# Vision-transformer block on eight cores: fourteen filler products in place of thirty-one ahead of and inside the first patch embedding

## The chip, the cores and the metric

The kernel runs on one Trainium2 chip, on 8 cores. Each core takes 16 of the 128 images and runs the same program; the cores exchange nothing. The metric is the device time of the slowest core, in microseconds (us), lower is better. One core has five engines that work side by side and signal each other by semaphores: TensorE (PE; its weight loads are a row of their own, PEld), VectorE (DVE), ScalarE (ACT), GpSimd (POOL) and SyncE (SP), which here only issues transfers (DMAs).

## The reference

All is float32, and the result is `h` for 128 images of 17 tokens with 192 channels.

```python
patches = conv(x, conv_w, stride 16) + conv_b        # 4x4 patches of 16x16x3
h = concat([cls_tok, patches + pos_table[ids]], 1)    # (128, 17, 192)
# a Mamba-like mixer on layernorm(h)
xz = layernorm(h) @ W_in                              # 192 -> 2 * 384
x_inner, z = split(xz, 2)
x_conv = silu(conv1d(x_inner, conv_w, 4 taps, 384 -> 384) + conv_b)
B, C = split(x_conv @ W_x, 2)                         # 16 states each
delta = softplus(x_conv @ W_dt + b_dt)
# scan over the 17 tokens: h_t = exp(delta*A) h_(t-1) + delta*x*B,  y_t = h_t . C
y = (ys + D * x_conv) * silu(z)
h = h + layernorm(y @ W_out) * gamma + beta
# an FFN with weights rounded to -1, 0, 1 and activations to 8 bits
h = h + bitlinear(silu(gate) * up)
```

## The kernel before

The 16 images of a core are two groups of eight (group 0 and 1). The patches of one group are 128 columns (8 images by 16 patches), so that one embedding is a product of 768 values per patch with 192 channels, made in six steps of 128 (`KP`), each a float32 product that the trace shows as two records. `half` is three such steps: `emb(0, 0)` makes the first three of group 0 from the transfer `in0`, `emb(0, 1)` makes the other three from the transfer `in1` and then one product with the position table (`kind_hot`, 17 rows). `emb(1, 0)` makes all six of group 1 from the transfer `x1` (its weights are in `in0` and `in1`), and its position product.

After an embedding comes its layer norm: DVE takes the moments from PSUM (`first_moments`, line 777), POOL the root (`root_x`, line 497), DVE normalises (`normalise`, line 785), PE turns the result (`turnx`, lines 1050 and 1052), ACT copies it (`normal_T`). Then PE makes `xin(0)` (line 1062) with the weights `wi`, ACT copies it (line 607), and PE makes the convolution of group 0 (`conv`, line 1087): twelve steps of one output block and one tap, each six records, 72 in all, which wait for the transfers `tap1`, `tap2`, `tap0`, `tap3` as they come to them. After the last one and ACT's silu (line 619) comes `dt(0, 0)` (line 1099), with the weights `wdx` (transfer `dtx`); from it come delta, the decays on ACT and the scans on DVE (30 units, line 865), which POOL weighs with C, PE sums (line 1165), and out of which the output product, the second norm and the FFN follow. POOL makes `spread_d` (line 520) ahead of its first root as soon as `in1` is there.

Transfers: SP issues all 13 loads at the start in the order `SP_ORDER` (in0, in1, x1, wi, tap2, tap1, tap0, tap3, raw1, dtx, raw2, wo, rows), line 449, one issue behind the other on one queue. ACT issues `kinds`.

The order of each engine's work is written out by hand in `PE_BEFORE`, `DVE_BEFORE`, `ACT_BEFORE` and `POOL_BEFORE`: for a unit number of the scans, what the engine does ahead of it. In `PE_BEFORE` an entry is (name, i, j, bank). PE takes its list strictly in order. `("warm", n, 0, bank)` is n filler products of 128x128 ones with ones, whose result nobody reads; `("zero", t, n, bank)` is n products with zeros into the sum of tile t. An entry with n = 0 issues no product. In unit 0 stand 13 + 18 fillers ahead of `emb(0, 0)`:

```python
def warm(n, _, b):
    for _ in range(n):
        pe.matmul(bank(b, P), ones[:], ones[:], start=True, stop=True)
...
for k in range(half * h, half if g == 0 and h == 0 else KP):
    if k == half:
        pe.wait_ge(S["in1_loaded"], 16)
```

The fillers wait only for `ones_set`, DVE's first instruction. `emb(0, 0)` waits for `in0`; `emb(0, 1)` for `in1`.

Of the kernel before, what the change touches and what calls it, by code (L numbers as in the profile page):

```python
# [116 lines left out]
def left_after_pairs(k):  # L117
# [10 lines left out]

SP_ORDER = ['in0', 'in1', 'x1', 'wi', 'tap2', 'tap1', 'tap0', 'tap3', 'raw1', 'dtx', 'raw2', 'wo', 'rows']
PE_BEFORE = {  # L130
    0: [("warm", 13, 0, 7), ("warm", 18, 0, 1), ("warm", 0, 0, 7), ("emb", 0, 0, 0), ("emb", 0, 1, 0),
        ("emb", 1, 0, 5), ("turnx", 0, 0, 4), ("turnx", 1, 0, 0), ("xin", 0, 0, 3), ("turnx", 2, 0, 6),
        ("conv", 0, 0, 3), ("conv", 0, 1, 3), ("warm", 0, 0, 7), ("conv", 0, 2, 3), ("conv", 0, 3, 0),
        ("conv", 0, 4, 0), ("conv", 0, 5, 0), ("conv", 0, 6, 3), ("w", 0, 0, 2)],
    1: [("conv", 0, 7, 0), ("conv", 0, 8, 5), ("conv", 0, 9, 5), ("conv", 0, 10, 5), ("conv", 0, 11, 5),
        ("warm", 0, 0, 1), ("dt", 0, 0, 3), ("bc", 0, 0, 1), ("xin", 1, 0, 5), ("dt", 0, 1, 3), ("warm", 0, 0, 7),
        ("dt", 0, 2, 6), ("w", 1, 0, 2)],
    2: [("dterm", 0, 0, 7), ("zero", 0, 0, 7), ("selB", 0, 0, 4), ("selC", 0, 0, 0), ("conv", 1, 0, 1),
        ("zero", 0, 0, 7), ("conv", 1, 1, 1), ("conv", 1, 2, 1), ("conv", 1, 3, 1), ("w", 2, 0, 6)],
    3: [("conv", 1, 4, 1), ("conv", 1, 5, 1), ("w", 3, 0, 5)],  # L140
    4: [("zero", 0, 0, 7), ("conv", 1, 6, 1), ("w", 4, 0, 5)],
# [1190 lines left out]
```

## Time and profile before

| | us |
|---|---|
| median of 3 runs | 106.73 (106.62 to 106.82) |
| the profiled execution's own time | 106.86 |
| its span, slowest core (7) | 105.1 |
| spans of the eight cores | 103.9 to 105.1 |
| mean granted clock of TensorE | 1.000; cores 5 and 7: 0.984 |
| PE busy | 97.2 (92% of the span) |
| DVE, ACT, POOL busy | 67.2, 64.4, 57.9 |

The span runs from a core's first to its last instruction; the execution's own time has 1.7 us more, which lie around it. Times in the trace are us from the start of the core's span. "Clock" in the trace is the share of TensorE's full clock that the chip granted. Records of products overlap: the busy time of one is longer than the step from one start to the next, and the ends are modelled, so steps are taken from starts.

### The profile page before, as it was taken

The page shows a single profiled execution, that of the slowest core. Times are in us where ns is not written, and L with a number is a line of the kernel's source. Part 1 is how long each engine was busy: PE and PEld are TensorE (multiplying, and loading weights), DVE is VectorE, ACT ScalarE, POOL GpSimd, SP SyncE. Part 2 cuts the span into 40 slices and gives each one's busy share as a digit, 9 for nine tenths or more (in the row PEclk, how much of TensorE's full clock was granted, in tenths as well). Part 3 has the DMA queues.
Part 4 walks back from the last instruction along what each step waited for, and adds up shares of the span by engine and source line. Part 5 has one row for each costly group of instructions (what it writes and reads, how often), then busy time and mean ns, then how long its engine had stood idle before and what let it go on. Part 6 is the DMA issues. An engine that isn't in the chain of part 4 may idle for free.

```text
span 105.1 us, 1993 instructions; the slowest of 8 cores (103.9 to 105.1 us)
## 1 busy us (share of the span) xinstructions
PE 97.2 (92%) x638; PEld 82.9 (79%) x638; DVE 67.2 (64%) x162; ACT 64.4 (61%) x168; POOL 57.9 (55%) x77
## 2 busy tenths in 40 slices
PE   5999987999799999999997999999999997787974
PEld 5999866999799999999763567856867697576863
DVE  1020331000048999999899987999989997883970
ACT  4001113404699999999999999997575212556540
POOL 6204421000000099999966999979999994226600
PEclk9999998599999999999999999999999999999999
DMA  1989999998500540000598200000000000000011
GB/s 10 289 218 264 299 339 316 344 315 303 201 19 9 112 163 0 0 6 4 97 182 192 111 0 6 0 0 0 0 0 0 0 3 0 0 0 9 0 30 50
DMA packets 3276, 10.23 MB, mean 97 GB/s; under 512 B 417, under 2 KB 1233, under 8 KB 3138
## 3 DMA queue, kind: packets, MB, share of 16 engines
q1 hardware_dynamic: 3248, 10.07, 33.5%
q8 instruction: 5, 0.08, 0.3%
q10 hardware_dynamic: 18, 0.03, 0.2%
q14 instruction: 5, 0.04, 0.1%
HBM read 9.68 MB, written 0.44 MB: 96 GB/s over the span
## 4 chain that ended last, share of the span: by engine, by line
PE 80%; DVE 11%; ACT 4%; issue 2%; POOL 1%; DVEq 0%; ACTq 0%
PE ps L1087 17%; PE ps L1165 14%; PE ps L1197 13%; PE ps L1020 10%; PE ps L1062 6%; PE ps L1099 4%; PE ps L1037 4%; PE ps L1211 2%; PE ps L1144 2%; DVE sm L987 2%; DVE rings L865 2%; PE ps L1110 1%; PE ps L1228 1%; PE ps L1040 1%; PE ps L1131 1%
## 5 line engine op out<-in xcount | busy, mean ns | idle before, releaser
L534 POOL TENSOR_TENSOR rings<-rings,Cs 128x408 f32<-128x408 f32 (+2 forms) x30 | 32.0, 1076 | 23.4 <-DVE rings L865 23.2
L865 DVE TENSOR_TENSOR_SCAN rings<-dec,ps 128x408 f32<-128x408 f32 (+2 forms) x30 | 30.7, 1050 | 1.2 <-PE ps L1165 0.4
L659 ACT ACTIVATE dec<-dlt,A 128x96 f32<-128x96 f32 (+1 forms) x96 | 28.9, 392 | 0.2 <-ACT cw L638 0.2
L1165 PE MATMUL ps<-rings,ident 128*128 128x255 f32 (+3 forms) x88 | 19.2, 368 | 0.0
L1165 PEld LDWEIGHTS ps<-rings,ident 128*128 128x128 f32 x88 | 15.5, 189 | 4.1 <-issue 1.6
L1087 PE MATMUL ps<-xinT,cw 128*128 128x128 f32 (+2 forms) x144 | 18.2, 289 | 0.2 <-ACT xinT L607 0.2
L1087 PEld LDWEIGHTS ps<-xinT,cw 128*128 128x128 f32 x144 | 17.7, 204 | 0.6 <-ACT xinT L607 0.6
L1197 PE MATMUL ps<-cw 85*128 85x425 f32 (+1 forms) x36 | 15.7, 548 | 1.0 <-DVE rings L865 1.0
L1020 PE MATMUL ps<-ones 128*128 128x128 f32 x118 | 15.4, 293 | 1.1 <-DVE ones L746 1.1
L1020 PEld LDWEIGHTS ps<-ones 128*128 128x128 f32 x118 | 15.1, 208 | 1.3 <-DVE ones L746 1.1
L791 DVE TENSOR_SCALAR xinT<-ps,head 128x136 f32<-128x136 f32 x6 | 1.9, 350 | 13.3 <-PE ps L1099 13.2
L1197 PEld LDWEIGHTS ps<-cw 85*128 85x128 f32 x36 | 6.5, 190 | 4.6 <-issue 4.2
L577 ACT ACT_TABLE_LOAD x6 | 7.7, 1283 | 1.4 <-PEq L1326 1.3
L540 POOL TENSOR_TENSOR rings<-rings 128x204 f32<-128x204 f32 (+1 forms) x12 | 7.9, 662 | 0.9
L855 DVE TENSOR_TENSOR ps<-ps,u 128x408 f32<-128x408 f32 x12 | 6.9, 579 | 0.5
L493 POOL TENSOR_TENSOR sm<-sm,mhalf 85x1 f32<-85x1 f32 (+1 forms) x9 | 5.0, 559 | 4.0 <-DVE sm L769 3.7
L1062 PE MATMUL ps<-xnT,wi 96*128 96x136 f32 x48 | 6.2, 282 | 0.8 <-ACT xnT L603 0.8
L1062 PEld LDWEIGHTS ps<-xnT,wi 96*128 96x128 f32 x48 | 5.8, 190 | 1.0 <-issue 1.0
L619 ACT ACTIVATE xc<-ps,head 128x136 f32<-128x136 f32 x6 | 2.0, 372 | 6.4 <-PE ps L1087 6.4
L1099 PE MATMUL ps<-xc,wdx 128*128 128x136 f32 x36 | 4.9, 286 | 0.6 <-ACT xc L619 0.6
L1099 PEld LDWEIGHTS ps<-xc,wdx 128*128 128x128 f32 x36 | 4.4, 190 | 0.9 <-issue 0.9
L520 POOL TENSOR_SCALAR diag_d<-ident,head 128x128 f32<-128x128 f32 x3 | 1.8, 605 | 5.8 <-DMA head<-first 5.8
(123 smaller groups left out, 118.9 us busy)
## 6 DMA issues: line engine op xcount, KB each, us to landing
cw<-conv_w SPq DMA_DIRECT2D x4, 576.0 KB, 13.4
Cs<-c_rows SPq DMA_DIRECT2D x2, 680.0 KB, 8.1
raw<-f_in SPq DMA_DIRECT2D x1, 1024.0 KB, 17.4
wdx<-w_dtx SPq DMA_DIRECT2D x1, 720.0 KB, 19.0
Cs<-c_rows SPq DMA_DIRECT2D x1, 612.0 KB, 4.8
wi<-w_in SPq DMA_DIRECT2D x1, 576.0 KB, 11.2
row<-rows SPq DMA_DIRECT2D x1, 544.0 KB, 20.1
head<-first SPq DMA_DIRECT2D x1, 525.5 KB, 7.8
```

Of the source, the lines that this page charges most:

```text
L534: product = pool.tensor_tensor(h, h, flat(Cs[t][:, s0:s0 + ns, :]), ALU.mult)
L540: pool.tensor_tensor(a, a, h[:, left * M[t]:], ALU.add).then_inc(S["pC_ready"], 1)
L577: act.preload_act_table_set(table)
L659: last = act.activation(to, src, ACT.Exp, scale=A[:, c, s:s + 1])
L855: dve.tensor_tensor(chunks(w, ns), chunks(bank(b, n), ns), u[:, c:c + 1, TCOL[t]].to_broadcast([P, ns, M[t]]), ALU.mult).then_inc(S["w_rea ...
L865: dve.tensor_tensor_scan(ring[k % RING][:, 0:n], flat(dec[g][:, c, TILES_OF[g].index(t), s0:s0 + ns, :]), w, 0.0, ALU.mult, ALU.add).then_ ...
L1020: pe.matmul(bank(b, P), ones[:], ones[:], start=True, stop=True)
L1062: last = pe.matmul(bank(b, N[g], P, m * N[g]), wi[:, c, first_col + m * P:first_col + (m + 1) * P], xnT[:, c, COLS[g]], start=(c == 0), st ...
L1087: last = pe.matmul(to, cw[:, tap, c, m * P:(m + 1) * P], src, start=(starts and c == 0), stop=(ends and c == IC - 1))
L1099: last = pe.matmul(bank(b, N[g], P, j * N[g]), wdx[:, c, m * P:(m + 1) * P], xc[:, c, COLS[g]], start=(c == 0), stop=(c == IC - 1))
L1165: last = pe.matmul(bank(b, nc_ * M[t], P, cs[0] * M[t]), ident[:], h[:, :, r * M[t]:(r + 1) * M[t]], start=False, stop=(end and r == left ...
L1197: pe.matmul(bank(b, ns * M[t]), uT[t][0:M[t], c * P:(c + 1) * P], wide_b[t][0:M[t], s0:s0 + ns, :], start=True, stop=True).then_inc(ready_ ...
```

## The change

The 13 + 18 fillers ahead of `emb(0, 0)` become 9, and 5 fillers are put between `emb(0, 0)` and `emb(0, 1)`: 14 in place of 31. An entry `("zero", 0, 0, 7)`, which issues no product, stands three entries later in unit 2. The other entries of unit 0 are the same and in the same order; the lists of DVE, ACT and POOL, and `SP_ORDER`, are as before.

```diff
 PE_BEFORE = {
-    0: [("warm", 13, 0, 7), ("warm", 18, 0, 1), ("warm", 0, 0, 7), ("emb", 0, 0, 0), ("emb", 0, 1, 0),
-        ("emb", 1, 0, 5), ("turnx", 0, 0, 4), ("turnx", 1, 0, 0), ("xin", 0, 0, 3), ("turnx", 2, 0, 6),
-        ("conv", 0, 0, 3), ("conv", 0, 1, 3), ("warm", 0, 0, 7), ("conv", 0, 2, 3), ("conv", 0, 3, 0),
-        ("conv", 0, 4, 0), ("conv", 0, 5, 0), ("conv", 0, 6, 3), ("w", 0, 0, 2)],
+    0: [("warm", 9, 0, 7), ("emb", 0, 0, 0), ("warm", 5, 0, 7), ("emb", 0, 1, 0), ("emb", 1, 0, 5),
+        ("turnx", 0, 0, 4), ("turnx", 1, 0, 0), ("xin", 0, 0, 3), ("turnx", 2, 0, 6), ("conv", 0, 0, 3),
+        ("conv", 0, 1, 3), ("warm", 0, 0, 7), ("conv", 0, 2, 3), ("conv", 0, 3, 0), ("conv", 0, 4, 0),
+        ("conv", 0, 5, 0), ("conv", 0, 6, 3), ("w", 0, 0, 2)],
...
-    2: [("dterm", 0, 0, 7), ("zero", 0, 0, 7), ("selB", 0, 0, 4), ("selC", 0, 0, 0), ("conv", 1, 0, 1),
+    2: [("dterm", 0, 0, 7), ("selB", 0, 0, 4), ("selC", 0, 0, 0), ("conv", 1, 0, 1), ("zero", 0, 0, 7),
         ("zero", 0, 0, 7), ("conv", 1, 1, 1), ("conv", 1, 2, 1), ("conv", 1, 3, 1), ("w", 2, 0, 6)],
```

## Rows read from the trace of the kernel before

**Rows 1.** The page's busy times, slowest core

```profile
PE 97.2 (92%) x638; PEld 82.9 (79%) x638; DVE 67.2 (64%) x162; ACT 64.4 (61%) x168; POOL 57.9 (55%) x77
```

**Rows 2.** Span and mean granted clock of three cores

```profile
core 4: 103.9 us, clock 1.000
core 5: 105.0 us, clock 0.984
core 7: 105.1 us, clock 0.984
```

**Rows 3.** Timeline, core 7: start, us, engine, line, operation, count, idle before

```profile
1.11 8.60 PE L1020 MATMUL ps<-ones 128*128 128x128 f32 x62 [1.11 <-DVE ones L746]
...
9.54 1.14 PE L1037 MATMUL ps<-rings 128*128 128x192 f32 x6
...
10.52 1.14 PE L1037 MATMUL ps<-head 128*128 128x192 f32 x6
10.99 0.56 POOL L497 TENSOR_TENSOR sx<-sx,mhalf 1x1 f32<-1x1 f32 x1
...
11.59 0.59 PE L1040 MATMUL ps<-kind_hot 17*128 17x192 f32 x2
11.59 0.37 DVE L785 TENSOR_SCALAR xn<-kind_hot,sx 1x192 f32<-1x192 f32 x1 [5.29 <-POOL sx L497]
...
12.11 1.24 PE L1037 MATMUL ps<-rings,xp 128*128 128x192 f32 x6
...
18.52 9.62 PE L1087 MATMUL ps<-xinT,cw 128*128 128x136 f32 x72 [0.22 <-ACT xinT L607]
...
28.70 0.93 PE L1099 MATMUL ps<-xc,wdx 128*128 128x136 f32 x6 [0.56 <-ACT xc L619]
```

**Rows 4.** Timeline of PE, core 7, cut at 4.6 us: the first 18 filler records

```profile
1.11 3.69 PE L1020 MATMUL ps<-ones 128*128 128x128 f32 x18 [1.11 <-DVE ones L746]
```

**Rows 5.** Timeline, core 7: when SP issued five loads (four in one row)

```profile
0.80 0.42 SPq L449 DMA_DIRECT2D rings<-first  x1
...
1.28 0.41 SPq L449 DMA_DIRECT2D head<-first  x1
...
1.72 0.42 SPq L449 DMA_DIRECT2D xp<-x  x1
...
2.93 3.33 SPq L449 DMA_DIRECT2D cw<-conv_w  x4
...
6.97 0.56 SPq L449 DMA_DIRECT2D wdx<-w_dtx  x1
```

**Rows 6.** DMA issues, core 7: KB, us from issue to landing (cw: the third, tap0)

```profile
wdx<-w_dtx SPq DMA_DIRECT2D x1, 720.0 KB, 19.0
...
head<-first SPq DMA_DIRECT2D x1, 525.5 KB, 7.8
rings<-first SPq DMA_DIRECT2D x1, 480.0 KB, 5.1
xp<-x SPq DMA_DIRECT2D x1, 384.0 KB, 9.6
...
cw<-conv_w SPq DMA_DIRECT2D x1, 576.0 KB, 14.1
```

**Rows 7.** Windows, core 7: PE, PEld, DVE, ACT, POOL busy, then granted clock

```profile
15.00:16.00 1.00, 0.47 (x4) 0.19 (x3) 0.44 (x2) 0.73 (x3) 0.45 (x1) 1.00 1.04 355
...
18.00:19.00 1.00, 0.78 (x4) 0.51 (x3) 0.00 (x0) 0.98 (x2) 0.00 (x0) 0.50 0.99 337
```

**Rows 8.** Core 4: timeline of ACT and PE, and the landing of x1

```profile
8.07 0.24 ACT L585 ACTIVATE A<-head 128x48 f32<-128x48 f32 x1 [5.44 <-DMA head<-first]
...
18.83 8.34 PE L1087 MATMUL ps<-xinT,cw 128*128 128x136 f32 x72 [0.42 <-ACT xinT L607]
27.73 0.93 PE L1099 MATMUL ps<-xc,wdx 128*128 128x136 f32 x6 [0.56 <-ACT xc L619]
...
xp<-x SPq DMA_DIRECT2D x1, 384.0 KB, 8.7
```

## The prediction, made before the changed kernel was run

> **What bounds the kernel now.** I read the page first. PE is busy 92% of the span [rows 1], so the question is which of its work is on the path. The page's chain of waits, followed in order of time on core 7, starts with the fillers and then stays with PE: fillers, the two embeddings, their transposes, xin, the convolution, dt. The timeline gives the places [rows 3]: fillers from 1.11, first half of embedding 0 at 9.54, its second half at 10.52, its position product at 11.59, embedding 1 at 12.11, the convolution at 18.52, dt at 28.70. From there to the end of the span it is 105.1 - 28.7 = 76.4 us. On core 4 the same stretch is 103.9 - 27.73 = 76.2 [rows 2, 8]. So what comes after dt has a fixed length on two cores that reach dt 0.97 us apart, and the time of the kernel is decided by when dt starts.
>
> Next, the DMA rows against that: what do the fillers hold back? Issue plus landing time gives for core 7 [rows 5, 6]: in0 at 0.80 + 5.1 = 5.9, in1 at 1.28 + 7.8 = 9.08, x1 at 1.72 + 9.6 = 11.32. The first half could run 3.6 us before it does, the second half 1.4 us before it does. On core 4, ACT's first work on in1 starts at 8.07 [rows 8], a microsecond earlier than on core 7; there in1 waits longer for PE.
>
> Last, the clock. Core 4 has clock 1.000; cores 5 and 7 have 0.984 [rows 2], and they are the two slowest. The windows show why: among the transposes PE is busy 0.47 of a us, and two us later core 7's granted clock is 0.50 [rows 7], the lower of its two levels (1.2 GHz); a mean of 0.984 over 105.1 us is 3.4 us of that level. The other six cores have 1.000. The convolution takes 28.70 - 18.52 = 10.18 to dt on core 7, and 27.73 - 18.83 = 8.90 on core 4 [rows 3, 8]: the half clock cost 1.28 us.
>
> **The change part by part.** What is added or removed is filler only; the products of the computation, their order, all transfers and the other engines' lists stay. The moved "zero" entry has a count of 0 and issues nothing: 0 us.
>
> (1) Nine fillers. They are 18 records and end by 1.11 + 3.69 = 4.80 [rows 4], 1.1 us before in0 lands at 5.9. In these records lies the rise of the array's pace: 18 records take 3.69 us, the other 44 of the 62 take (9.71 - 4.80) = 4.91, or 0.112 each against about 0.2 [rows 3, 4]. The rise is inside the first nine on core 7, so it is kept. A core on which it would come later loses no more than the half pace of the next step, which is (2), and has slack there.
>
> (2) The first half. It starts at about 5.95 and takes 0.98 (9.54 to 10.52, rows 3): 6.93. Five fillers are 10 records of 0.112: 8.05. All of this lies under the wait for in1 at 9.08; slack 1.0 us. At half pace both would take 4.2 in place of 2.1 and end at 10.15, 1.1 us too late: that is the upper bound of this step on core 7. I take 0, since the rise is seen at nine fillers.
>
> (3) The second half. It starts at 9.11 with in1, takes 1.07 (10.52 to 11.59), and its position product 0.52 (11.59 to 12.11) [rows 3]: embedding 0 is done at 10.70, 1.41 us earlier than before.
>
> (4) Embedding 1. PE could start it at 10.70, but x1 lands at 11.32: start 11.35, against 12.11. The gain is cut from 1.41 to 0.76 here. On core 4: in1 at 8.05, embedding 0 done at 9.65, x1 at about 1.72 + 8.7 = 10.4, start 10.45. Embedding 1 and all to the convolution took 18.52 - 12.11 = 6.41 on core 7, and I keep it.
>
> (5) Does anything else hold the transposes? DVE takes its list in order: the statistics of embedding 0 stand behind the class token's normalisation, which stands behind POOL's root at 10.99 to 11.55 and ends at 11.96 [rows 3]; POOL's start hangs on in1, which doesn't move. So the statistics start at 11.98 at best, and moments, aggregate, root and normalisation, four steps of 0.37 to 0.56 each with their gaps (about 1.7 us), end near 13.7. PE is with embedding 1 until 11.35 + 1.96 + 0.5 = 13.9 or so. The cover is thin, 0.2 us, but it holds: 0 us, bound +0.2 us if it doesn't.
>
> (6) The convolution: 11.35 + 6.41 = 17.76 on core 7. It needs tap0 for its 13th record, 12 x 8.34/72 = 1.39 later, at 19.15; the third of the four tap loads is issued two thirds of the way into their common row, at 4.6, and lands at 4.6 + 14.1 = 18.7 [rows 5, 6]. It holds by 0.4. Core 4 would start at 16.86 and want tap0 at 18.25; its x1 took 0.9 us less to land than core 7's [rows 6, 8], which puts tap0 near 17.8. Bounds: 0 to +0.5 us; I take 0. tap3 is wanted after 36 records, at 17.76 + 4.17 = 21.9. From tap0's landing to wdx's it is 7.3 us, in which tap3, raw1 and wdx land (576 + 1024 + 720 KB); tap3's share of that is 1.8, an estimate of 20.5.
>
> (7) dt: 17.76 + 8.90 = 26.66 at full clock. Its weights land at 6.97 + 19.0 = 25.97 [rows 5, 6]: 0.7 us to spare, so dt can't gain more than another 0.7 on this core whatever the fillers do.
>
> The sum for core 7: 26.66 + 76.4 = 103.1 (gain 0.76 from the fillers and 1.28 from a clock that stays up). For core 4: 10.45 + 6.41 + 8.90 + 76.2 = 102.0. If one of the seven cores with early loads has the half-clock stretch, it comes to 102.0 + 1.28 = 103.3. Two of eight had it before, and the shape of the quiet stretch between embedding and convolution is the same after the change, so that one of the seven has it is likelier than not. The two ways to be slowest give 103.1 and 103.3; I take 103.2. The execution's own time is 106.86 - 105.14 = 1.72 more: 104.9. The median of the runs is 0.13 under that execution: 104.8.
>
> **Rivals.** (A) is the above: 103.9 to 105.3 as a time; the lower end is that of eight cores near core 4's 102.0 + 1.72 = 103.7, the upper end is 0.5 us for a tap. What speaks for it: every step from 9.11 on is the same work at measured lengths. Chance 0.62.
>
> (B) A half-clock stretch falls on the core that is also last with its loads: 11.35 + 6.41 + 10.18 + 76.4 = 104.3, or 106.0 as a time, 105.9 on the scale of the median. That is what core 7 had in the trace. Chance 0.21.
>
> (C) The change does nothing measurable, since a later thing sets the scans' start. For it speaks only that raw2, wo and rows, behind wdx in the queue, land after 26 us; against it the equal 76 us behind dt on two cores. 106.7. Chance 0.06.
>
> (D) Slower: the fillers were what kept the clock up. After the change PE has two holes, 4.8 to 5.9 and 8.05 to 9.08, and a third one of 0.65 before embedding 1, and idle time of about that size lay ahead of core 7's half clock [rows 7]. If the clock falls ahead of embedding 1, its 12 records take 1.96 us more, and if it falls again before the convolution, 1.28 more: 103.1 + 1.96 + 1.28 = 106.3 in span, 108.1 as a time. One such fall alone gives 105.0 or 106.8, no change; it needs both to decide. Against it: full 128-row products and fillers stand on both sides of each hole, where the stretch before the known fall has products of 1 and 17 rows besides its idle time. Chance 0.11, of which 0.03 end as no change.
>
> The Trainium skill ("TensorE: Matmul & The Clock Gate", the section on HAM oscillation) warns of this very shape: a stream of products cut up by waits for transfers goes back to the half clock at each wait, and it advises to wait first and then compute in one piece. By that rule the time would be that of (D), 108.1; the trace agrees in part, since core 7 was at half clock after such a stretch and core 4, whose products take the same steps, was not.
>
> **How the numbers follow.** A measurement of this kernel can tell about 0.2% from no change. Faster: A, B and 0.01 of C: 0.84; same: 0.04 of C and the mild part of D: 0.07; slower: the rest of D and 0.01 of C: 0.09. The likeliest is A with 104.8. The range holds A and B: 103.9 to 106.1, which leaves out some 0.17, and takes in the bounds of steps 2, 5 and 6. A's own range is 103.9 to 105.3.
>
> **What the profile after would show.** Fillers: 18 records from 1.11, ended before 5.2 on all cores; first half right at in0 (5.5 to 6.1), ten filler records at 0.112 behind it, second half within 0.05 us of in1; embedding 1 at x1's landing, not at the end of embedding 0 (11.3 on a core as late as 7, 10.0 to 10.5 on the others); convolution 6.4 later, with no idle time at its 13th record; dt at 25.4 to 26.7; 76.0 to 76.4 from dt to the end. The granted clock between 4 and 14 us is 1.00 throughout; a 0.50 there is rival D, one at 14 to 20 on the last core rival B. The prediction is wrong if embedding 1 is not released by x1, if the products between in1 and the convolution step at half pace, or if the 76 us behind dt grow because something there had waited for loads.

## The result: 1.1% faster in the comparison, and a time that scatters

| | before | changed |
|---|---|---|
| median of all runs | 106.73 us (20 runs, 106.31 to 106.93) | 106.37 us (20 runs, 104.87 to 111.57) |
| ratio of the runs compared | | 0.9895, 95% interval 0.987 to 0.9921 |
| the same on a second chip | 106.87 us (17 runs, 106.52 to 107.07) | 106.52 us (12 runs, 105.44 to 107.32), 0.9955 (0.9927 to 0.9982) |
| profiled execution, span by core | 103.9 to 105.1 | 101.7 to 103.5 |
| its own time | 106.86 | 105.19 |

The ratio leaves out runs more than 1.5% above the fastest of the same kernel; for the changed kernel these are half of the 20, and they belong to it, as the experiments show, so the median of all runs, 0.34% lower, stands beside it. By the first figure the time is 105.6, inside the range and 0.8 us over the predicted 104.8; by the second it is over the range's top.

The profiled execution is near the sum: 103.5 in span where 103.2 was predicted. But it gets there in another way. The page of the changed kernel (busy times) and the spans with mean granted clock:

```profile
PE 94.6 (91%) x604; PEld 80.1 (77%) x604; DVE 67.1 (65%) x162; ACT 64.7 (62%) x168; POOL 57.9 (56%) x77
```

```profile
core 1: 101.7 us, clock 1.000
core 2: 102.8 us, clock 0.983
...
core 5: 103.5 us, clock 1.000
core 6: 103.3 us, clock 0.983
core 7: 102.0 us, clock 1.000
```

The slowest core, 5, has clock 1.000. Its timeline (start, us, engine, line, operation, count, idle before), beside [rows 3] and [rows 4]:

```profile
1.11 4.21 PE L1020 MATMUL ps<-ones 128*128 128x128 f32 x18 [1.11 <-DVE ones L746]
6.27 2.29 PE L1037 MATMUL ps<-rings 128*128 128x192 f32 x6 [0.96 <-DMA rings<-first]
8.35 2.12 PE L1020 MATMUL ps<-ones 128*128 128x128 f32 x10
10.31 1.14 PE L1037 MATMUL ps<-head 128*128 128x192 f32 x6
...
11.90 1.24 PE L1037 MATMUL ps<-rings,xp 128*128 128x192 f32 x6
...
18.32 8.34 PE L1087 MATMUL ps<-xinT,cw 128*128 128x136 f32 x72 [0.43 <-ACT xinT L607]
...
27.22 0.93 PE L1099 MATMUL ps<-xc,wdx 128*128 128x136 f32 x6 [0.56 <-ACT xc L619]
```

The first half takes 8.35 - 6.27 = 2.08 where it took 0.98 before, and the ten filler records 1.96 where 1.12 was expected: the array ran at half pace. The nine fillers took 4.21 against 3.69, so the rise had not come in them. Its in1 and x1 were issued at 1.26 and 1.71 (timeline of SP) and took this long to land (DMA issues):

```profile
head<-first SPq DMA_DIRECT2D x1, 525.5 KB, 8.2
xp<-x SPq DMA_DIRECT2D x1, 384.0 KB, 9.5
```

So in1 was there at 9.46, and the second half started at 10.31: 0.85 late, within the bound of 1.1 that step 2 gave. Embedding 1 then started at 11.90, 1.59 behind the second half, though x1 had landed at 11.21: it was not x1 that released it but PE's own late work, which cost 0.7 us. From there on the lengths are those of the prediction: the convolution 6.42 later, dt 8.90 later, and 103.5 - 27.2 = 76.3 to the end.

On four of the eight cores (0, 2, 3, 6) embedding 1 starts 0.12 to 0.17 behind x1, as predicted; on the other four PE is last. Core 7 (timeline, PE) has embedding 1 at 9.43, and now the convolution does wait for tap0, 0.78 us in front of its 13th record, which step 6 had put at 0 to 0.5:

```profile
15.85 1.60 PE L1087 MATMUL ps<-xinT,cw 128*128 128x136 f32 x12 [0.43 <-ACT xinT L607]
18.23 7.01 PE L1087 MATMUL ps<-xinT,cw 128*128 128x128 f32 x60 [0.78 <-DMA cw<-conv_w]
```

Core 2 has the half-clock stretch (windows; the clock is the first figure behind POOL's busy time), as core 7 had before [rows 7]:

```profile
15.00:16.00 1.00, 1.00 (x10) 0.83 (x8) 0.00 (x0) 0.13 (x1) 0.00 (x0) 0.85 1.04 322
16.00:17.00 1.00, 0.78 (x4) 0.55 (x3) 0.00 (x0) 0.98 (x2) 0.00 (x0) 0.50 1.06 343
```

Over the 20 runs, 43 of the 160 core records have a clock below 1, and in 15 of 20 runs the slowest core is one of them. Where the half clock lay in the runs that were not profiled is not shown; a mean of 0.984 has the size of the one stretch above. Cores at 0.983 or 0.984 have a median span of 103.4, those at 1.000 of 102.1. The two runs at 108.89 and 111.57 have a slowest core with clock 0.968 and 0.938.

### The profile page after: what moved, and what is told of

Its sections match the earlier page's. It is cut to its first block, busy times and chain, and to the rows that moved or that the text cites. A ratio compares the mean times of both kernels' runs of the same rounds, so it can differ in the third digit from the quotient of the medians.

```text
span 103.5 us, 1924 instructions; the slowest of 8 cores (101.7 to 103.5 us)
## 1 busy us (share of the span) xinstructions
PE 94.6 (91%) x604; PEld 80.1 (77%) x604; DVE 67.1 (65%) x162; ACT 64.7 (62%) x168; POOL 57.9 (56%) x77
## 4 chain that ended last, share of the span: by engine, by line
PE 54%; ACT 28%; DVE 8%; DMA 5%; issue 3%; POOL 1%; ACTq 0%; DVEq 0%
ACT dec L659 14%; PE ps L1197 14%; PE ps L1165 13%; PE ps L1087 8%; DMA rings<-first 5%; PE ps L1037 5%; PE ps L1020 4%; ACT L577 2%; PE ps L1211 2%; DVE sm L987 2%; PE ps L1062 2%; ACT spl L628 1%; PE ps L1228 1%; ACT f L677 1%; ACT spl L627 1%
## 5 line engine op out<-in xcount | busy, mean ns | idle before, releaser
L1087 PE MATMUL ps<-xinT,cw 128*128 128x128 f32 (+2 forms) x144 | 16.9, 277 | 0.4 <-ACT xinT L607 0.4
L1087 PEld LDWEIGHTS ps<-xinT,cw 128*128 128x128 f32 x144 | 16.5, 191 | 0.7 <-ACT xinT L607 0.7
L1020 PE MATMUL ps<-ones 128*128 128x128 f32 x84 | 13.1, 322 | 1.1 <-DVE ones L746 1.1
L1020 PEld LDWEIGHTS ps<-ones 128*128 128x128 f32 x84 | 12.8, 237 | 1.3 <-DVE ones L746 1.1
## 6 DMA issues: line engine op xcount, KB each, us to landing
cw<-conv_w SPq DMA_DIRECT2D x4, 576.0 KB, 13.8
```

The lines of the kernel that those rows point to most:

```text
L1087: last = pe.matmul(to, cw[:, tap, c, m * P:(m + 1) * P], src, start=(starts and c == 0), stop=(ends and c == IC - 1))
```

## The experiments

The theories put against each other: C, the clock's state on single cores (when it rises, whether it falls behind a hole) takes back the gain; L, the landings alone set the slowest core; P, fillers cost what PE takes for them, wherever they stand. Theory D in the first expectation is another thing than the prediction's rival D: it says that what stands behind dt has grown. All edits are to `PE_BEFORE[0]`, unless said. The times are medians of all runs of the kernel; the ratio is to the kernel before on the same chip, made like the one above. Three sets of four ran each on a chip of its own: `after_again`, `nine_only`, `no_fillers` and `after_held`; `all_ahead`, `before_held`, `thirteen` and `thirteen_held`; `nine_between_held`, `all_filled`, `x1_late` and `thirteen_held` again. Across the sets the ratios are what can be compared.

### The changed kernel again

> The changed kernel once more, beside its variants. Theory C (the clock): its runs scatter by a us or more because cores differ in when the array's pace rises and in whether they have a 3.4 us stretch at half clock; median 105.2 to 106.5, and the slowest core of the profile has either late filler records at half pace or a granted clock of 0.50 before 20 us. Theory L (the loads): the slowest core is simply the one whose x1 landed last; same median, scatter no more than that of the landings, some 0.5 us. Theory D (downstream): dt to the end would have grown past 76.4 us.

106.52 us (12 runs), ratio 0.9955. In 10 of the 12 runs the slowest core has a clock below 1. In the profile it is core 1, with both losses of theory C at once: half pace in the first half and the fillers (second half at 10.30, in1 at 8.47), and clock 0.984 with the convolution lasting to dt 28.49 - 18.70 = 9.79:

```profile
6.08 2.29 PE L1037 MATMUL ps<-rings 128*128 128x192 f32 x6 [0.76 <-DMA rings<-first]
8.16 2.30 PE L1020 MATMUL ps<-ones 128*128 128x128 f32 x10
10.30 1.14 PE L1037 MATMUL ps<-head 128*128 128x192 f32 x6
...
18.70 9.23 PE L1087 MATMUL ps<-xinT,cw 128*128 128x136 f32 x72 [0.22 <-ACT xinT L607]
28.49 0.93 PE L1099 MATMUL ps<-xc,wdx 128*128 128x136 f32 x6 [0.56 <-ACT xc L619]
```

Four of its eight cores (0, 1, 3, 5) took the first half at that pace, and on only one (core 2) did x1 release embedding 1 within 0.2 us of its landing. dt to the end is 76.2 to 76.4 on all eight, so nothing speaks for theory D.

### Without the five, and without any

```diff
-("emb", 0, 0, 0), ("warm", 5, 0, 7), ("emb", 0, 1, 0)
+("emb", 0, 0, 0), ("warm", 0, 0, 7), ("emb", 0, 1, 0)
```

> Nine fillers ahead of embedding 0, none between its halves. Theory C: the hole between first half and in1 grows from 1.0 to about 2.2 us, so that on several cores the clock is at half for second half and embedding 1 (1 to 2 us more there); slowest core 104 to 106, time 106.3 to 108, not better than before. Theory L: PE waits for in1 and x1 anyway, so the five are worth nothing: within 0.2 us of the changed kernel.

108.50 us (6 runs), ratio 1.0126 (1.0088 to 1.0163): slower than before. The timeline of core 3 of its profile, span 109.4, mean clock 0.922:

```profile
6.96 1.24 PE L1037 MATMUL ps<-rings 128*128 128x192 f32 x6 [1.87 <-DMA rings<-first]
9.44 2.29 PE L1037 MATMUL ps<-head 128*128 128x192 f32 x6 [1.24 <-DMA head<-first]
...
12.59 2.29 PE L1037 MATMUL ps<-rings,xp 128*128 128x192 f32 x6
...
19.39 3.06 PE L1062 MATMUL ps<-xnT,wi 96*128 96x136 f32 x12 [0.56 <-ACT xnT L603]
...
23.10 9.36 PE L1087 MATMUL ps<-xinT,cw 128*128 128x136 f32 x72 [0.22 <-ACT xinT L607]
```

The first half ran at full pace; behind the hole to in1 everything is at half, and its windows show 0.50 from 9 to beyond 24 us. This is rival D, at a kernel five fillers away from the changed one. It did not fall everywhere: cores 2 and 4 of the same profile passed holes of 1.61 and 1.10 us ahead of in1 at full pace.

```diff
-("warm", 9, 0, 7), ("emb", 0, 0, 0), ("warm", 5, 0, 7),
+("warm", 0, 0, 7), ("emb", 0, 0, 0), ("warm", 0, 0, 7),
```

> No filler ahead of embedding 0 nor inside it. Theory C: first half, second half and embedding 1 run at the lower pace on all cores: 0.98 + 1.96 + some 0.3 us more behind in1, so that dt comes 2 to 3 us later than in the changed kernel: about 107.5 to 109, with little scatter. Theory L: within 0.3 us of the changed kernel.

109.49 us (6 runs, 108.27 to 123.17), ratio 1.0171 (1.014 to 1.0202). The middle is in the expected span, the little scatter is not: cores of one profile end from 102.1 to 108.1, by whether the pace rose ahead of embedding 1 (four cores, 102.1 to 103.7) or inside it (four cores, 105.5 to 108.1). So L is out, and fillers are worth 2 to 3 us here.

### The same fourteen, all ahead

```diff
-("warm", 9, 0, 7), ("emb", 0, 0, 0), ("warm", 5, 0, 7),
+("warm", 14, 0, 7), ("emb", 0, 0, 0), ("warm", 0, 0, 7),
```

> The same fourteen fillers, all ahead of embedding 0, none between its halves. Theory C: at the lower pace they end near 7.3 us and the clock has risen on all cores by then; but the hole from the first half's end (7 to 8.5) to in1 is up to 1.5 us, so some cores fall to half clock behind it: 106 to 107.5, between the changed kernel and the one with nine alone. Theory P (only the number of fillers counts): the time of the changed kernel within 0.2 us.

107.00 us (6 runs, 104.77 to 110.22). The ratio of 0.9821 rests on the two runs of 104.77 and 105.04 and says only how fast it is when the slowest core doesn't fall. Core 2 of its profile, clock 0.968, span 105.0, is at half pace in embedding 1 (12.58 - 10.66 = 1.92 for six records) behind holes of 0.75 and 0.66 us, and again in the convolution:

```profile
8.24 1.24 PE L1037 MATMUL ps<-head 128*128 128x192 f32 x6 [0.75 <-DMA head<-first]
...
10.66 2.12 PE L1037 MATMUL ps<-rings,xp 128*128 128x192 f32 x6 [0.66 <-DMA xp<-x]
...
19.04 9.32 PE L1087 MATMUL ps<-xinT,cw 128*128 128x136 f32 x72 [0.22 <-ACT xinT L607]
```

The medians alone, 107.00 against 106.37 and 106.52 on other chips, are too close for this scatter to decide against P. The clocks say more: in four of the six runs the slowest core has a mean clock of 0.968 or less, in the changed kernel in at most four of 32. So the place of the five counts, and not only the number of fillers.

### Fillers where PE waits for ACT's copies ("held")

```diff
-("turnx", 1, 0, 0), ("xin", 0, 0, 3), ("turnx", 2, 0, 6), ("conv", 0, 0, 3),
+("turnx", 1, 0, 0), ("warm", 5, 0, 7), ("xin", 0, 0, 3), ("turnx", 2, 0, 6), ("warm", 3, 0, 7), ("conv", 0, 0, 3),
```

> The changed kernel with five fillers between the transposes and xin and three between the last transpose and the convolution, where PE waits for ACT's copies (0.8 and 0.4 us idle). Theory C: the half-clock stretches at 14 to 20 us vanish, the time falls by 0.5 to 1.0 us against the changed kernel, to about 105.0, with less scatter. Theory L: no change, or 0.1 to 0.2 us more for the fillers that stand in the way.

105.63 us (6 runs, 105.20 to 118.11), ratio 0.9871 (0.9851 to 0.9891), against 106.52 for the changed kernel beside it: 0.9 us less. All clocks of the profile are 1.000, and from the convolution to dt it is 8.83 us on six cores (8.86 and 9.01 on the others). What is left is the late rise; the slowest core, 4, span 103.5:

```profile
5.83 2.29 PE L1037 MATMUL ps<-rings 128*128 128x192 f32 x6 [0.51 <-DMA rings<-first]
7.91 2.34 PE L1020 MATMUL ps<-ones 128*128 128x128 f32 x10
10.04 1.35 PE L1037 MATMUL ps<-head 128*128 128x192 f32 x6
```

The lesser scatter that theory C expected did not come: one of the six runs took 118.11 us, with two cores at 0.849 and 0.850 and three more below 1, and one took 107.19 with all clocks at 1.000 and one core at 105.5. Neither was profiled, and their causes stay open.

### The same on the kernel before

> The kernel before with five fillers between transposes and xin and three before the convolution. Theory C: the half-clock stretch is gone on all cores, which gives what the slowest core lost to it, about 0.5 us (its cores without the stretch ended at 104.6 in the profile, the slowest with it at 105.1): 106.1 to 106.4. Theory L and a theory that the stretch costs nothing because the loads bind there: 106.8.

106.90 us (12 runs), ratio 1.0006 (0.9993 to 1.0018): nothing, and my figure of 106.1 to 106.4 missed, though the clock is 1.000 in all 96 core records. The timeline of core 2, span 105.1, says why:

```profile
1.11 10.03 PE L1020 MATMUL ps<-ones 128*128 128x128 f32 x62 [1.11 <-DVE ones L746]
10.97 1.14 PE L1037 MATMUL ps<-rings 128*128 128x192 f32 x6
```

Its pace rises late, so the 31 fillers end 1.43 us later than core 7's in [rows 3]. The eight fillers added have a small price too: from embedding 1 to dt it is 15.43 us on core 0 here, against 15.32 on core 0 of the kernel before. In the kernel before there are two kinds of slow core: those that rise early and have the half-clock stretch, and those that rise late and spend more time on the fillers themselves. Both end at 105. Take one away and the other stays. That the time before scatters by so little fits this, but is not shown by it.

### More fillers ahead of in0

```diff
-("warm", 9, 0, 7), ("emb", 0, 0, 0), ("warm", 5, 0, 7),
+("warm", 13, 0, 7), ("emb", 0, 0, 0), ("warm", 5, 0, 7),
```

> Thirteen fillers ahead of embedding 0 in place of nine, five between its halves as in the changed kernel. Theory C: the cores that took the first half at half pace (three or four of eight in two profiles, where it began the second half at 9.9 to 10.3) now rise ahead of it, so the second half starts within 0.1 us of in1 on nearly all; the half-clock stretches at 14 to 20 us stay: 0.2 to 0.5 us below the changed kernel, about 105.5 to 106.1. Theory L: no change. A theory P, that fillers only cost PE time: later by up to 4 x 0.21 = 0.9 us on cores still at the lower pace.

105.47 us (6 runs, 104.38 to 106.88), ratio 0.984 (0.9797 to 0.9883). The first half steps at full pace on all eight cores of the profile, and the second half starts within 0.3 us of in1 on five (I had expected 0.1 on nearly all); on the three whose in1 is early (7.7 to 7.9) it comes 0.6 to 0.9 later, and these end at 101.6 to 102.2, where it costs nothing. The stretch stays: in three of six runs the slowest core has a clock below 1, in two of them the time is over 106.5. The slowest core of the profile, 2 (span 103.4, clock 1.000), shows a wait that the prediction did not have:

```profile
6.79 1.24 PE L1037 MATMUL ps<-rings 128*128 128x192 f32 x6 [0.65 <-DMA rings<-first]
...
25.43 1.06 ACT L677 ACTIVATE f<-raw 128x1024 bf16<-128x1024 f32 x1 [1.53 <-DMA raw<-f_in]
...
27.25 0.93 PE L1099 MATMUL ps<-xc,wdx 128*128 128x136 f32 x6 [1.06 <-ACT xc L619]
```

ACT takes its list in order, and the FFN weights of `raw1` stand ahead of the silu that dt needs. They landed late, so that PE waited 1.06 us for ACT where 0.56 is usual.

### Both

> Thirteen ahead, five between the halves, five between transposes and xin, three before the convolution. Theory C: neither the late rise nor the half-clock stretch is left; all cores step at full pace from the first half on and are bound by x1, tap0 and wdx, slowest span 102.5 to 103.1, time 104.2 to 104.9, scatter of the runs like that of the landings. Theory L: the time of the changed kernel.

> thirteen_held again, as the yardstick of the other three on this chip: median 105.0 to 105.5, with one or two of six runs over 106 by a core that dropped to half clock behind the hole ahead of in1.

105.28 us (6 runs), ratio 0.9829 (0.9797 to 0.9862) on the chip of `thirteen`, with two runs of 106.11 and 109.43 in which the slowest core had clock 0.984 and 0.952. That misses the expected 104.2 to 104.9, and it is not clear of `thirteen` beside it (0.984): there the eight fillers of "held" bought nothing that can be measured. On another chip 104.32 us (6 runs, 103.96 to 104.92), ratio 0.9783 (0.9751 to 0.9816), and no core below 1.000: this is the fastest version, 2.2% below the kernel before there, and better than I expected. The slowest core, 5, span 103.1, has the path that the prediction described for a late core, at last without a loss:

```profile
6.22 1.24 PE L1037 MATMUL ps<-rings 128*128 128x192 f32 x6 [0.48 <-DMA rings<-first]
...
9.24 1.24 PE L1037 MATMUL ps<-head 128*128 128x192 f32 x6 [0.66 <-DMA head<-first]
...
11.31 1.21 PE L1037 MATMUL ps<-rings,xp 128*128 128x192 f32 x6 [0.30 <-DMA xp<-x]
...
17.87 8.27 PE L1087 MATMUL ps<-xinT,cw 128*128 128x136 f32 x72
26.70 0.93 PE L1099 MATMUL ps<-xc,wdx 128*128 128x136 f32 x6 [0.56 <-ACT xc L619]
```

### Filling the last holes

```diff
-("warm", 5, 0, 7), ("emb", 0, 1, 0), ("emb", 1, 0, 5),
+("warm", 9, 0, 7), ("emb", 0, 1, 0), ("emb", 1, 0, 5),                    # nine_between_held
+("warm", 9, 0, 7), ("emb", 0, 1, 0), ("warm", 3, 0, 7), ("emb", 1, 0, 5), # all_filled
```

> As thirteen_held, with nine fillers in place of five between the halves of embedding 0. Theory C: the hole ahead of in1 is then under 0.7 us on every core; the odd runs in which a core drops to a mean clock of 0.95 to 0.97 (104.4 and 107.7 us on one core in two of six runs of thirteen_held) go away, median 104.8 to 105.2, highest under 106. Cores with early loads end 0.3 us later, which costs nothing. Theory P (fillers cost PE time): 0.3 to 0.45 us slower than thirteen_held.

> As nine_between_held, and three fillers more between embedding 0 and embedding 1, where PE waits for x1. Theory C: the last hole ahead of the convolution is filled; no run over 106, median 104.7 to 105.1. Theory P: 0.3 us slower again, since not every core waits for x1.

105.00 (104.66 to 105.33, ratio 0.9839) and 105.68 us (105.39 to 105.98, ratio 0.9902), 0.7 and 1.4 us more than 104.32 beside them. No core fell in either, but none fell in `thirteen_held` on that chip, so the fillers added bought nothing there, and theory P's price came out more than in full. Whether they would help on the chip where `thirteen_held` had falls was not tried. With nine, the second half starts at 9.1 to 10.0 on every core, whatever its in1 (7.1 to 8.7): PE is now last everywhere. Core 6, whose in1 was there at 7.27 when ACT took it:

```profile
7.58 2.17 PE L1020 MATMUL ps<-ones 128*128 128x128 f32 x18
9.59 1.14 PE L1037 MATMUL ps<-head 128*128 128x192 f32 x6
```

### Is x1 the gate?

```diff
-SP_ORDER = ['in0', 'in1', 'x1', 'wi', 'tap2', ...
+SP_ORDER = ['in0', 'in1', 'wi', 'x1', 'tap2', ...
```

> As thirteen_held, with x1 issued behind wi in place of ahead of it. Its load then lands about 2 us later, where wi lands now (12.3 to 13.4), and wi no later than now. If x1 is what starts embedding 1 (my step 4), everything behind moves by that: dt 1.7 to 2.2 us later, time 107.0 to 107.5 and more where the 2.5 us hole drops the clock. If PE's work or the norm of embedding 0 is what sets it, the time moves by less than 1 us.

108.40 us (4 runs, 108.28 to 108.52), ratio 1.0155, 4.1 us over `thirteen_held` beside it, more than the 2 us of the landing. On all eight cores of the profile embedding 1 starts 0.10 to 0.18 us behind x1's landing; in `thirteen_held` on this chip x1 releases it on four, the slowest among them, and on the other four PE's own work is last. In all four runs the slowest core has clock 0.968. Core 1 of its profile (clock 1.000, span 104.3) shows the landing alone: PE idle 1.62 us, embedding 1 at 12.46, everything behind it at the known lengths. The slowest core, 6 (span 106.8, clock 0.968), adds the clock: half pace begins in embedding 1 and lasts to 20 us.

```profile
12.46 1.21 PE L1037 MATMUL ps<-rings,xp 128*128 128x192 f32 x6 [1.62 <-DMA xp<-x]
13.51 1.14 PE L1037 MATMUL ps<-head,xp 128*128 128x192 f32 x6
```

```profile
11.99 1.22 PE L1037 MATMUL ps<-rings,xp 128*128 128x192 f32 x6 [1.49 <-DMA xp<-x]
13.04 1.84 PE L1037 MATMUL ps<-head,xp 128*128 128x192 f32 x6
```

## Why the prediction was right and where it was not

**What bounds the kernel** held: dt to the end took 76.0 to 76.6 us on every core of every profile, from dt at 25.0 to 33.0. So did the chain's lengths at full pace: 1.59 from the second half to embedding 1, 6.4 to the convolution, 8.90 to dt.

**Step 2 failed.** "I take 0, since the rise is seen at nine fillers" was read off core 7, where the 18 records took 3.69 us [rows 4]. The trace before had other cores. On core 1 (timeline of PE, cut at 4.9 us, then the first half) the same 18 records took as long as later on core 5 of the changed kernel, and the first half came 1.2 us later than core 7's:

```profile
1.11 4.21 PE L1020 MATMUL ps<-ones 128*128 128x128 f32 x18 [1.11 <-DVE ones L746]
...
10.71 1.14 PE L1037 MATMUL ps<-rings 128*128 128x192 f32 x6
```

In the changed kernel's two profiles, one and four of the eight cores took all of the first half and nearly all of the fillers behind it at half pace (about 2.08 us for the half), and on a sixth the rise came inside the first half. (18 records in 4.21 us are no loss by themselves: four other cores of the first profile had the same 4.21 and took the first half in 1.1 us, since the pace had risen by then.) In the clearest cases the second half started 1.8 and 2.2 us after in1 (10.30 against 8.47, 9.92 against 7.67), so the upper bound of 1.1 us, worked out for core 7's late in1, was too small as well. With 13 fillers ahead none of 48 cores in six profiles took the first half at half pace; with nine it was seven of 24 in three (the changed kernel's two and `after_held`). Because core 7's fillers stood for those of all, the prediction also missed that the 31 fillers cost a late-rising core 1.4 us more. That is how the kernel before could be at 105 on two kinds of core (`before_held`).

The wait for in0 is part of it. On the changed kernel's core 5, with 0.96 us idle ahead of in0, the pace rose near 10 us; with 31 fillers and no gap the latest core seen (`before_held`, core 2) was at full pace from about 7 us, by its records per us (6 from 6 to 7 us, 11 from 7 to 8).

**Step 3** held only in its lengths: embedding 0 was ready 1.6 us behind the start of the second half wherever the pace was full, but the second half started within 0.1 us of in1 on six of the 16 cores of the two profiles. **Step 4** failed with step 2 on the cores that matter: x1 released embedding 1 on five of the 16, and on the slowest core of either profile it had landed 0.7 and 1.8 us earlier. The prediction had named this as a sign of its being wrong. Where the first half keeps full pace, x1 is the gate on the core with the latest loads: on its second chip `thirteen_held` has it so, and `x1_late` moved it and the rest followed.

**Step 5**: right in its size. The chain over POOL and DVE did not show in the start of xin: from embedding 1 it is 4.1 us on every core of the profile. The cover was a little thicker than its 11.35 + 1.96 + 0.5 (which is 13.8), since embedding 1 and its position product take 2.57 us (11.90 to 14.47 on core 5).

**Step 6**: a wait of 0.78 us on core 7, past the bound of 0.5. On an early core it costs nothing that the kernel's time sees, since it ends at 102.0. (The issue of tap0 at 4.6 is half of the way into the common row and not two thirds; the figure is right.) **Step 7**: right about the weights of dt, for which cores 1 and 4 waited; they ended at 101.7 and 101.8. It left out ACT's work on `raw1` ahead of dt, which held core 0 (PE waited 1.00 in place of 0.56) and, in `thirteen`, the slowest core.

**The sum** of 103.2 is near the 103.5 of the profiled execution by luck: it was made of a full pace on the core with late loads, or a half-clock stretch on an early one, and the slowest core had neither; it lost 0.7 us to the late rise. The range held the result, but the likeliest rival's own range (A, 103.9 to 105.3) did not; 105.6 lies between A's top and B's 105.9, and 106.37 above both. The chances were off because a half-clock stretch on a slower core (B, 105.9) got 0.21, while in 15 of 20 runs the slowest core had a clock below 1, and the median of the slowest spans is 104.6. A late rise (about 1 us) and the stretch (1.3 us) can be on the same core, as in `after_again`: dt at 28.49, where 27.2 is a late rise alone. `after_held` gave back 0.9 us and `thirteen_held`, on two other chips, is 1.2 and 2.2 below the 106.52 (105.28 and 104.32); the predicted 104.8 is reached only by versions without these losses.

**Rival D** was right as a mechanism and wrong for this change: the five fillers between the halves are what keeps it off (`nine_only`, 108.50). Two of the 20 runs (108.89, 111.57) have such a low clock on the slowest core. That it was the holes ahead of embedding 1 in just those two runs is argued from their clocks, as they were not profiled.

The Trainium skill ("TensorE: Matmul & The Clock Gate", HAM oscillation) tells of a kernel whose clock goes back to half at every wait for a transfer, in an example with waits of some 3 to 5 us; its remedy is to do all the products of a tile before the next wait. The traces agree in part: the fall came behind shorter holes, of 1.87 and 1.24 us on core 3 of `nine_only` and of 0.75 and 0.66 on core 2 of `all_ahead`, but not at every one, as cores 2 and 4 of `nine_only` passed 1.61 and 1.10 us at full clock.

**Open**: why a core falls behind one hole and not behind another of the same size, and why the share of cores that fall differs between chips (`thirteen_held`: 3 of 48 on one, none of 48 on another).

## What to carry to other kernels

A filler has two prices, its time at the pace that the array has at that point, and the clock that is lost without it; read both on all eight cores, since the slowest one sets the time and they differ in state, not in program. Fillers belong in the holes where PE waits for a transfer or a copy, and no more than end before that wait does: here 13, 5, 5 and 3 in place of 31 in one block gave 1.7% on one chip and 2.2% on another, and four more between the halves lost 0.7 us again. A median that holds still while one loss is removed (`before_held`) can mean that a second kind of core stands at the same time.

## What the runs showed of the hardware

The granted clock in the trace did not show the pace at the start: core 5 of the changed kernel has 1.00 from 7 to 8 us, with 4 records in that microsecond (windows; PE busy and records, then clock), and there six records of the first half took 2.08 us, where they take 0.98 at full pace:

```profile
7.00:8.00 1.00, 1.00 (x4) 1.00 (x4) 0.00 (x0) 0.00 (x0) 0.00 (x0) 1.00 0.92 286
```

So a mean clock of 1.000 does not clear a core; the step between the starts of equal records does. A fall once begun can last: on core 3 of `nine_only` the mean of 0.922 over 109.4 us is 17 us of half clock, from the second half of embedding 0 into the convolution (windows from 9 to 25 us show 0.50), with PE busy most of that time.
